# Two post-norm layers: K and V in token rows, a packed halo tile with paired column tiles, centred input, probabilities scaled on GpSimd

## What was changed

Tile 0 becomes a packed tile: 128 partitions by 128 columns, with the halo's 64 tokens twice, columns 0 to 127 in partitions 0 to 63 and 128 to 255 in the others. Products into it are two matmuls with 64 stationary columns each, one for either half of the partitions (wo0, halo_down, k1(0), v1(0)). Its layer norm joins the statistics of the two halves by two small copies. K is made in token rows like V (k1(w), by tile); the sum of squares is a DVE reduction, rope and scaling are done in rows, and turn_k transposes the result into k1_t; sums_k and spread_k on TensorE and square_sums_k on POOL are gone. The input of attn1 is only centred (`centre`): q and k don't depend on its scale but for the epsilon, which is scaled with the variance (rms_eps), v is multiplied by the norm's factor in its copy, and so is the residual in seed(2). probs is split: reciprocal on DVE (inverse_sums), product on POOL. The step lists and banks are new. The own tile's other products and everything after attn1 are the same.

The diff, cut to what is spoken of:

```diff
 FRONT_TENSOR = (
...
+    ("pv0", 0, 3), ("scores0", 1, 3), ("pv0", 1, 1), ("pv0", 1, 2), ("pv0", 1, 3), ("turn0", 0), ("turn0", 1),
+    ("prep_down", 0), ("at0", 0), ("at0", 1), ("wo0", 0, 0), ("wo0", 1, 0), ("wo0", 0, 1), ("wo0", 1, 1),
+    ("prep_down", 1), ("prep_down", 2), ("prep_down", 3), ("xt_first", 0, 0), ("xt_first", 1, 1), ("xt_first", 1, 0),
+    ("hada", 1), ("hada", 0),)
...
 FRONT_GPSIMD = (
...
+    ("tree_piece", 0, 0), ("tree_piece", 0, 2), ("tree_piece", 0, 3), ("tree_piece", 0, 1), ("tree_piece", 1, 1),
+    ("tree_piece", 1, 2), ("tree_piece", 1, 0), ("mask_halo", 0), ("tree_piece", 1, 3), ("tree_piece", 2, 1),
+    ("mask_halo", 1), ("tree_piece", 2, 0), ("tree_piece", 2, 3), ("tree_piece", 2, 2), ("ln_stats", 0, 0),
+    ("ln_stats", 0, 1), ("scale_down", 0), ("scale_down", 1), ("scale_down", 2), ("scale_down", 3),)
...
 TENSOR_ORDER = (
...
+    ("halo_down", 0), ("halo_down", 1), ("halo_down", 2), ("halo_down", 3), ("halo_down", 4), ("halo_down", 5),
+    ("xt", 1), ("halo_down", 6), ("halo_down", 7), ("q1", 0), ("k1", 1), ("q1", 1), ("xt", 0), ("q1", 2), ("k1", 0),
+    ("sums_q", 0), ("v1", 1), ("q1", 3), ("sums_q", 1), ("turn_k", 1), ("sums_q", 2), ("turn_k", 0), ("q1", 4),
+    ("scores1", 0), ("q1", 5), ("sums_q", 3), ("scores1", 1), ("v1", 0), ("sums_q", 4), ("scores1", 2), ("q1", 6),
+    ("sums_q", 5), ("scores1", 3), ("turn_p", 0), ("q1", 7), ("scores1", 4), ("turn_p", 1), ("turn_p", 2),
+    ("sums_q", 6), ("scores1", 5), ("pv1", 0), ("turn_p", 3), ("scores1", 6), ("out1", 0), ("sums_q", 7), ("pv1", 1),
+    ("scores1", 7), ("turn_p", 4), ("out1", 1), ("out1", 2), ("turn_p", 5), ("out1", 3), ("turn_p", 6), ("pv1", 2),
+    ("pv1", 3), ("turn_p", 7), ("out1", 4), ("out1", 5), ("pv1", 4), ("out1", 6), ("out1", 7),)
...
 VECTOR_ORDER = (
...
+    ("ln_stats", 1), ("ln_rows", 1), ("ln_stats", 0), ("rope_q", 0), ("rope_sum_q", 0), ("ln_rows", 0),
+    ("sums_k", 1), ("rope_k", 1), ("rope_sum_k", 1), ("sums_k", 0), ("rope_k", 0), ("eps_q", 0), ("rope_sum_k", 0),
+    ("scale_k", 1), ("scale_k", 0), ("rope_q", 1), ("eps_q", 1), ("rope_q", 2), ("eps_q", 2), ("rope_sum_q", 1),
+    ("rope_q", 3), ("bounds", 0), ("rope_sum_q", 2), ("eps_q", 3), ("rope_q", 4), ("bounds", 1), ("eps_q", 4),
+    ("rope_sum_q", 3), ("inverse_sums", 0), ("rope_sum_q", 4), ("bounds", 2), ("eps_q", 5), ("inverse_sums", 1),
+    ("rope_q", 5), ("bounds", 3), ("inverse_sums", 2), ("rope_q", 6), ("rope_sum_q", 5), ("bounds", 4),
+    ("inverse_sums", 3), ("rope_sum_q", 6), ("eps_q", 6), ("bounds", 5), ("rope_q", 7), ("inverse_sums", 4),
+    ("rope_sum_q", 7), ("bounds", 6), ("eps_q", 7), ("inverse_sums", 5), ("bounds", 7), ("inverse_sums", 6),
+    ("inverse_sums", 7),)
...
 GPSIMD_ORDER = (
...
+    ("ln_stats", 1), ("square_sums_q", 0), ("square_sums_q", 1), ("inverse_k", 1), ("inverse_k", 0),
+    ("square_sums_q", 2), ("inverse_q", 0), ("square_sums_q", 3), ("inverse_q", 1), ("ln_stats", 0),
+    ("square_sums_q", 4), ("inverse_q", 2), ("inverse_q", 3), ("square_sums_q", 5), ("inverse_q", 4), ("probs", 0),
+    ("square_sums_q", 6), ("probs", 1), ("probs", 2), ("inverse_q", 5), ("probs", 3), ("square_sums_q", 7),
+    ("inverse_q", 6), ("probs", 4), ("inverse_q", 7), ("probs", 5), ("probs", 6), ("probs", 7),)
...
                 products0[w] += 1
-                mm = nc.tensor.matmul(o[:, 0:C], a_t[:, kb, w * HALO:w * HALO + P], w_vo[:, kb, C:2 * C],
-                                      start=False, stop=products0[w] == KB, skip_group_check=True)
+                if w:
+                    mm = nc.tensor.matmul(o[:, 0:C], a_t[:, kb, HALO:NA], w_vo[:, kb, C:2 * C],
+                                          start=False, stop=products0[w] == KB, skip_group_check=True)
+                else:
+                    for h in range(2):
+                        mm = nc.tensor.matmul(o[h * HALO:(h + 1) * HALO, 0:P], a_t[:, kb, 0:HALO],
+                                              w_vo[:, kb, C + h * P:C + (h + 1) * P],
+                                              start=False, stop=products0[w] == KB, skip_group_check=True)
...
             def halo_down(i):
 
                 o, done = acc["y", 0]
-                mm = nc.tensor.matmul(o[:, 0:C], hid[:, i, 0:P], dn0[:, i, :], start=False,
-                                      stop=i == NI - 1, skip_group_check=True)
+                for h in range(2):
+                    mm = nc.tensor.matmul(o[h * HALO:(h + 1) * HALO, 0:P], hid[:, i, 0:HALO], dn0[:, i, h * P:(h + 1) * P],
+                                          start=False, stop=i == NI - 1, skip_group_check=True)
...
+            def k1(w):
+
+                load_wait(pe, "kv1")
+                emptied(pe, ("xt", 2, w))
+                o, done = claim(("k1", w), BANKS["k1"][w])
+                for kb in range(KB):
+                    if w:
+                        mm = nc.tensor.matmul(o, x2[:, kb, HALO:NA], w_kv1[:, kb, 0:KV * HD1], start=kb == 0, stop=kb == KB - 1)
+                    else:
+                        wk = w_kv1[:, kb, 0:KV * HD1].rearrange("p (z d m) -> p z d m", z=2, d=QUADS)
+                        for d in range(QUADS):
+                            mm = nc.tensor.matmul(o[d * HALO:(d + 1) * HALO, 0:C], x2[:, kb, 0:HALO], wk[:, :, d, :],
+                                                  start=kb == 0, stop=kb == KB - 1)
...
+            def turn_k(w):
+
+                pe.wait_ge(k_scaled[w], 1)
+                o, done = claim(("turn_k", w), BANKS["turn_k"][w])
+                for b in range(2 * QUADS if w else 2):
+                    mm = nc.tensor.transpose(o[:, b * P:(b + 1) * P], kn[w][:].rearrange("p z h i -> p (z h i)")[:, b * P:(b + 1) * P], ident)
+                mm.then_inc(done, 1)
...
                     emptied(act, ("pv0", w))
-                nc.scalar.copy(ps[:, 6 + w, 0:C], rows[:, w, :]).then_inc(seeded, 1)
+                o = ps[:, 6 + w, 0:C if w else P]
+                if layer == 2:
+                    act.wait_ge(ln_rstd, ln_no[1, 1])
...
-                nc.scalar.copy(v1r[:, w, :], o).then_inc(done, 1)
+                if w:
+                    nc.scalar.activation(v1r[HALO:P, 0, :], o[0:HALO, :], ACT.Copy, scale=rstd[0:HALO, 1:2])
+                    nc.scalar.activation(v1r[:, 1, :], o, ACT.Copy, scale=rstd[:, 1:2]).then_inc(done, 1)
+                else:
+                    nc.scalar.activation(v1r[0:HALO, 0, 0:C], o[0:HALO, 0:C], ACT.Copy, scale=rstd[0:HALO, 0:1])
+                    nc.scalar.activation(v1r[0:HALO, 0, C:2 * C], o[HALO:P, 0:C], ACT.Copy, scale=rstd[HALO:P, 0:1]).then_inc(done, 1)
...
-                link(nc.vector.bn_stats(stats[:, w, :], ps[:, 6 + w, 0:C]))
-                link(nc.vector.bn_aggr(mv[:, w, :], stats[:, w, :]))
+                if w:
+                    link(nc.vector.bn_stats(stats[:], ps[:, 7, 0:C]))
+                    link(nc.vector.bn_aggr(mv[:, 1, :], stats[:]))
+                else:
+                    link(nc.vector.bn_stats(stats_halo[:, 0, :], ps[:, 6, 0:P]))
+                    nc.vector.tensor_copy(stats_halo[0:HALO, 1, :], stats_halo[HALO:P, 0, :])
+                    link(nc.vector.tensor_copy(stats_halo[HALO:P, 1, :], stats_halo[0:HALO, 0, :]))
+                    link(nc.vector.bn_aggr(mv[:, 0, :], stats_halo[:].rearrange("p h s -> p (h s)")))
...
+            def centre(w):
+                o, done = take(dve, ("y", 1, w))
+                nc.vector.tensor_scalar(rows[w], o[:, 0:C if w else P], mv[:, w, 0:1], None, ALU.subtract).then_inc(done, 1)
+                link(nc.vector.tensor_scalar(rms_eps[:, w:w + 1], mv[:, w, 1:2], HD1 * RMS_EPS, LN_EPS * HD1 * RMS_EPS,
+                                             ALU.mult, ALU.add))
+
...
+                o, done = take(dve, ("k1", w))
+                heads = KV if w else 4
+                for a in range(2):
+                    last = nc.vector.tensor_tensor(parts_k[w][:, a], o[:, 0:heads * HD1].rearrange("p (z h i) -> p z h i", z=2, h=heads),
+                                                   rope_tab_k[:, w, a].rearrange("p z (h i) -> p z h i", h=1).to_broadcast(
+                                                       [P, 2, heads, HALF]), ALU.mult)
+                last.then_inc(done, 1)
+
+            def rope_sum_k(w):
+                emptied(dve, ("k1", w))
+                link(nc.vector.tensor_tensor(kr[w][:], parts_k[w][:, 0], parts_k[w][:, 1, ::-1], ALU.add))
+
+            def sums_k(w):
+                dve.wait_ge(k_squared[w], 1)
+                link(nc.vector.tensor_reduce(ss_k[w][:], squares_k[w][:].rearrange("p h z i -> p h (z i)"), AX.X, ALU.add))
+                nc.vector.tensor_scalar(ss_k[w][:], ss_k[w][:], rms_eps[:, w:w + 1], None, ALU.add).then_inc(k_eps[w], 1)
+
+            def scale_k(w):
+                dve.wait_ge(rk_done[w], 1)
+                heads = KV if w else 4
+                nc.vector.tensor_tensor(kn[w][:], kr[w][:],
```

(37 more changed lines are left out.)

300 lines of the change are left out of this document (133 added, 167 removed), and 15 rows, old and new, of tables (FRONT_TENSOR, TENSOR_ORDER).

## The program it belongs to

```
x = LN(x + attn0(x))   # 16 heads of 16; weights relu(q.k/4 + 0.1), causal, divided by their sum
x = LN(x + ffn0(x))    # signs and Hadamard transforms around silu(gate) * up and down, inter 1024
x = LN(x + attn1(x))   # 32 query heads on 8 key heads of 64: q, k = rope(rms_norm(.) * w)
                       # window of 64 tokens, softmax, then w_out (2048 to 256)
x = LN(x + ffn1(x))    # silu(gate) * up, down, hidden 1024
```

## Baseline

| | us |
|---|---|
| median of three runs (lowest, highest) | 124.78 (124.30, 124.88) |
| the profiled execution's own time | 124.19 |
| its span on the slowest core | 122.4 |
| TensorE, something in flight | 109.8 |
| DVE, ACT, POOL busy | 59.1, 54.1, 41.8 |

### One profiled run, no edit

One profiled execution on the slowest core, in us unless ns is written; L12 is line 12 of the kernel. 1 busy time (PEld: TensorE's weight loads), 2 busy tenths in 40 slices (PEclk: granted clock), 3 DMA queues, 4 the chain that ended last, 5 costly groups with the idle time before them and its releaser, 6 DMA issues.

```text
span 122.4 us, 2682 instructions; the slowest of 8 cores (120.7 to 122.4 us)
## 1 busy us (share of the span) xinstructions
PE 109.8 (90%) x991; PEld 80.2 (66%) x991; DVE 59.1 (48%) x200; ACT 54.1 (44%) x156; POOL 41.8 (34%) x49
## 2 busy tenths in 40 slices
PE   6999999996999899999999979978999989599950
PEld 2354564454574799977998769356877768299930
DVE  6005535452555134534398778388797620512231
ACT  4014453562838432152243326677787947122100
POOL 1000399999358300001223965825053000100010
PEclk9999999999999999999999996799999999999999
DMA  4999999999999981000000000000000000000001
GB/s 87 296 254 285 310 329 332 310 347 345 340 329 321 353 327 56 0 0 0 0 0 0 5 0 0 5 0 3 5 3 5 0 3 0 0 5 0 0 0 43
DMA packets 2461, 14.38 MB, mean 117 GB/s; under 512 B 272, under 2 KB 528, under 8 KB 1296
## 3 DMA queue, kind: packets, MB, share of 16 engines
q1 hardware_dynamic: 2448, 14.21, 36.2%
HBM read 14.08 MB, written 0.13 MB: 116 GB/s over the span
## 4 chain that ended last, share of the span: by engine, by line
PE 51%; issue 15%; POOL 12%; DMA 9%; DVE 5%; ACT 3%; SPq 1%; POOLq 1%; DVEq 0%; ACTq 0%
DMA down_tree<-in_down 9%; PE psum L526 9%; POOL down_tree L1067 9%; PE psum L559 7%; PE psum L658 6%; PE psum L620 4%; PE psum L584 4%; PE psum L545 3%; DVE scores_bounded L1022 3%; PE psum L537 2%; PE psum L643 2%; PE psum L572 2%; PE psum L629 2%; POOL weights_t L1075 2%; PE psum L470 2%
## 5 line engine op out<-in xcount | busy, mean ns | idle before, releaser
L1067 POOL TENSOR_TENSOR down_tree<-down_tree 128x512 f32<-128x512 f32 x12 | 15.0, 1274 | 13.5 <-DMA down_tree<-in_down 13.3
L1080 POOL TENSOR_TENSOR ln_rstd<-ln_var_eps,minus_half 128x1 f32<-128x1 f32 x6 | 3.3, 551 | 43.0 <-DVE ln_var_eps L917 42.9
L823 ACT ACTIVATE probs<-scores_bounded,minus_max 128x128 f32<-128x128 f32 x32 | 12.4, 390 | 2.4 <-DVE minus_max L1022 2.4
L1111 POOL TENSOR_TENSOR rms_inverse_q<-sums_q,minus_half 128x4 f32<-128x4 f32 x8 | 8.7, 1094 | 9.7 <-DVE sums_q L1013 9.7
L526 PE MATMUL psum<-x_t_hadamard,ug 128*128 128x192 f32 x64 | 11.5, 328 | 0.4 <-ACT x_t_hadamard L790 0.4
L898 DVE TENSOR_SCALAR weights_t<-psum 128x384 f32<-128x384 f32 (+1 forms) x16 | 7.7, 520 | 8.4 <-PE psum L417 8.4
L1022 DVE CUSTOM_DVE_ANT_0 scores_bounded<-psum,tables,rms_inverse_q 128x128 f32<-128x128 f32 x32 | 9.3, 347 | 4.8 <-PE psum L620 4.8
L751 ACT ACTIVATE weights_t<-psum,minus_threshold 128x384 f32<-128x384 f32 (+1 forms) x16 | 8.0, 551 | 8.2 <-PE psum L417 8.2
L526 PEld LDWEIGHTS psum<-x_t_hadamard,ug 128*128 128x128 f32 x64 | 10.6, 190 | 1.0 <-ACT x_t_hadamard L790 0.7
L559 PE MATMUL psum<-x_t_layer,w_q 128*128 128x128 f32 x64 | 9.2, 296 | 0.0
L658 PE MATMUL psum<-w_out,out_t 128*128 128x256 f32 x32 | 8.2, 389 | 0.6 <-ACT out_t L838 0.5
(11 more groups left out here) (119 smaller groups left out, 203.4 us busy)
## 6 DMA issues: line engine op xcount, KB each, us to landing
ug<-in_ug SPq DMA_DIRECT2D x2, 1024.0 KB, 15.9
w_q<-in_w_q SPq DMA_DIRECT2D x2, 1024.0 KB, 24.3
w_out<-in_wout SPq DMA_DIRECT2D x1, 2048.0 KB, 31.4
ug<-in_ug SPq DMA_DIRECT2D x1, 2048.0 KB, 16.9
x_t_and_w_qk<-in_first SPq DMA_DIRECT2D x2, 512.0 KB, 5.8
down_tree<-in_down SPq DMA_DIRECT2D x1, 1024.0 KB, 11.5
...
down<-in_down SPq DMA_DIRECT2D x1, 1024.0 KB, 32.7
```

The source lines that it names most:

```text
L823: e = nc.scalar.activation(pr[:, u % 3, r, :], sm[:, u % 3, r, :], ACT.Exp, bias=negm[:, u, r:r + 1], scale=-1.0, accum_out=psum1[:, u, r: ...
L1067: nc.gpsimd.tensor_tensor(o[:, :, z, :, cols], a[:, :, 0, :, cols], a[:, :, 1, :, cols], ALU.subtract if z else ALU.add).then_inc(tree_don ...
L1111: nc.gpsimd.tensor_tensor(rq[:, u, :], ss_q[:, u, :], half[:, 0:4], ALU.pow).then_inc(rq_done, 1)
```

## Expected

TensorE, in flight 90% of the span, was taken to bound most stages, GpSimd the front's joints. Savings of 0.4 (front), 1.5 (to scores1(0)) and 1.6 (head groups) make 3.5 from 124.19: 120.7 us, range 118.2 to 123.4.

## On the chip

New time over old: 0.9596, so faster.

The changed kernel takes 119.46 us (median of 4 runs, 119.23 to 119.63); the kernel before, run beside it, 124.54 (4 runs, 123.95 to 124.88). The ratio is 0.9596 with a 95% interval of 0.9551 to 0.964: 5.1 us faster, where 3.5 were forecast. The profiled execution of after took 119.54 us, that of before 124.19.

A forecast was written before the change was run, and what follows sets the result against it.

The forecast's parts named there:

- Front: Stage to 41 us, tree pieces to feed-forward: 0.4 us saved, bounds 0 and 0.9.
- in the time in which TensorE waits for the layer norm's rows: Front: prep_down(3) ahead of xt_first fills TensorE's wait, minus 0.86 on the path, about half kept by DVE and GpSimd norm steps.
- I take 0: Front: wo0 of the halo as column pairs ends earlier, partly offset by two more small DVE copies; no net gain.
- The earlier mask: Front: second mask after nine pieces instead of ten starts pv0(1, 2) 1.25 us earlier but gains nothing, bound 0 to 0.2.
- halo_down: Turn into second attention: paired column tiles at 0.27 a pair take 2.2 instead of 3.46 us, 1.3 saved.
- Centring: Before xt(1): rows ready about 0.75 us earlier without the power, but this wait is off the path either way.
- halo_down to scores1(0): Turn into second attention: scores1(0) at 69.8 against 71.33, 1.5 us saved, bounds 0.5 and 2.3.
- K arrives late: Rival: DVE's K chain puts scores1(0) at 71, total 121.9; chance 0.13, shared with a second clock loss.
- Head groups: From scores1(0): steps of 2.55 us, pass 29.4 against 31.1, 1.6 saved; bounds minus 1.5 and plus 4.5.
- the walk with every wait covered: Head groups: following the queues without any waits, the pass ends at 96.5.
- GpSimd bound: Rival, head groups: probs, inverse_q and square sums stretch steps to 3.8 us, total 126.2; chance 0.09.
- Clock: Head groups: core 6's lower clock cost about 1.6 us; a second such stretch with late K gives 123.5, shared chance 0.13.

The follow-up runs named there:

- m: d with both masks earlier on GpSimd (after five and eight tree pieces) and prep_down(3) behind xt_first again: 119.84 us; prep_down(0) to feed-forward 9.15.
- d: Changed kernel with wo0's order back, last xt_first in bank 1 and copied before sign_down(2): 119.45 us; prep_down(0) to feed-forward 9.48 against 9.99.
- experiment i: Changed kernel with one tree piece back ahead of the second mask_halo on GpSimd: 120.71 us; first tree piece to prep_down(0) unchanged at 17.60.
- experiment h: Changed kernel with the second attention's input fully normed again instead of centred: 120.38 us; halo_down to scores1(0) 14.50, +0.67.
- experiment j: Kernel before with only the product with the inverse sums moved to GpSimd: 125.13 us; scores1(0) to scores1(7) 21.88 against 21.15.
- experiment g: Changed kernel with the product with the inverse sums back on DVE: 121.83 us; scores1(0) to scores1(7) 18.61, +1.72.
- e: Changed kernel with halo_down's products issued so neighbours use the same half of the partitions: 121.75 us; halo_down to scores1(0) 15.18, +1.34.

## Looking back

### Why the forecast came out as it did

**Front: wrong, in sign.** The forecast saved 0.4; the stage lost 0.81. The step that failed is prep_down(3) "in the time in which TensorE waits for the layer norm's rows", of which half was to be kept. PE's timeline of before, core 0, shows how much waiting there was to fill:

```profile
38.93 0.34 PE L480 MATMUL psum<-early_constants,x_rows 64*128 64x64 f32 x2
39.42 0.44 PE L480 MATMUL psum<-early_constants,x_rows 128*128 128x128 f32 x2 [0.16 <-DVE x_rows L922]
```

0.16 us, for an operation of 0.86. Where it stands first it costs 0.33 (m against d). The rest of the loss I had at nothing: wo0's new order 0.20 ("I take 0"; DVE's first statistics start 3.54 us after prep_down(0), against 2.92 in d), and the bank of the last xt_first, 0.07 alone and up to 0.31 once wo0's order is back. The earlier mask gains nothing, as forecast, and experiment i shows it. What I missed there is the first mask: it now stands after seven pieces, before after six, and TensorE waits for it. PE's timeline, core 0 of after:

```profile
25.45 0.86 PE L438 MATMUL psum<-weights_t,v_and_ones 128*32 128x192 f32 x16 [1.40 <-POOL weights_t L1118]
```

The tree chain of GpSimd hides this as long as the clock holds.

**halo_down: right, 2.1 us against 2.2.** The two rows are 1.46 (59.11 less 57.65) and 0.62. pv1's row was the right neighbour; its 0.27 a pair was a little high for six pairs in 1.46.

**Centring: wrong.** "This wait is off the path either way" fell; experiment h prices it at 0.67. I had placed x_rows with the power at 57.65 and TensorE at 57.15, that is 0.5 late, and still wrote that it was off the path. The two numbers stood one sentence apart and were not compared. The sum did not suffer, since it took TensorE's time and the centring is part of the change.

**halo_down to scores1(0): 2.0 against 1.5.** The halo's part, first halo_down to q1(0), fell from 3.87 (core 0) to 2.45, and q1(0) to scores1(0) from 11.98 to 11.38, with q1(5) moved out of it. TensorE's sum for it was 11.8, with 1.0 for each q1, where three in a row take 2.68. The forecast then took 69.8, earlier than the 70.05 of its own TensorE path, and gave no reason beyond "interleaved": the stage came out earlier still only because that term was oversized. DVE's chain was 8.0 and took 7.94 (61.74 to 69.68), and the reduction that had no row took 0.69, against 0.65. turn_k waits 0.39 for it: DVE does bound this stage by a little, the rival "K arrives late" without its delay.

**Head groups: right in mechanism, too small.** Steps of 2.41 against 2.55, the tail 10.95 against 11.5, the pass 27.85 against 29.4. Of the 1.55, TensorE's work was 26.17 instead of 26.9, 0.7, and idle 1.66 instead of 2.5, 0.85. probs took 1.07 instead of 1.2. Both terms were mis-sized, the idle time more: the walk with every wait covered gives 96.5 - 69.8 = 26.7, and the truth lay between it and the 29.4 taken, a little nearer to the walk.

**GpSimd bound: did not happen.** It is busy 13.60 of 16.88 us, its longest product is 1.20 in this window, and experiment j shows where a wait for it can come from: the order of the queue, with the product ready 1.7 us before it starts. For the size of the product, the rows show 1.07 against DVE's 0.69, 1.55 times. The Trainium skill, "GPSIMD Engine Reference", Engine selection, has about twice; by it a product would take 1.4 us (an estimate, twice the 0.69), and GpSimd's work in this stretch (five products, 1.09 each on core 0) would be 15.2 instead of 13.6 us. The trace does not agree with the factor for this shape.

**Clock: half seen.** I kept the loss of 1.6 in the forecast, as a risk on either side. In the old order 7 of 24 core profiles lost it in this stage (2 of before, 4 of its second profile, 1 of j: 22.98 against 21.88). In the new order, in after and ten experiments, 0 of 88 did. In the old order every core waits 0.85 to 0.89 us before scores1(1) and again before a later one; on all seven the clock fell behind one of these, 0.9 us later on two and 2.4 to 3.0 us later on five. Now the longest wait there is 0.43 (core 0). That the waits are the cause is not shown: experiment g, in the new order, has such a wait on every core, and none of its eight lost the clock in this stage. PE's timeline of g, core 0:

```profile
79.28 0.70 PE L627 MATMUL psum<-k_t,roped_q 32*64 32x128 f32 x32 [0.89 <-DVE minus_max L1068]
```

The stages save 4.16 and the timed medians 5.1; the remaining 0.9 fits to a clock loss that no longer decides the slowest core, but landing moves single times by more, and no run here separates the two.

**Feed-forward to halo_down, +0.09.** Not forecast. It appears in every run of the new kernel, with the overlap (after) and without it (e), and so belongs to the turn from full to 64-column products: from the last full product's row to the first halo_down are 0.60 us (56.85 to 57.45, core 0), in before 0.51 (56.39 to 56.90). The Trainium skill, "TensorEngine Tiling (Array Packing)", Key Properties, says that changing the mode drains the engine; by these rows the change costs about 0.1 us here, and no run shows how much of it is the drain.

Together: 3.5, less 1.2 in the front and 0.1 in the feed-forward, plus 0.5 in the turn and 1.45 in the pass (3.05 against 1.6), is 4.15, the stages' 4.16. The total came within its range in part because misses of both signs cancel.

### What to carry to other kernels

Mark the start of the same few operations on every core, and compare stage by stage: it told 0.1 us apart here, where the total moves by a microsecond with landing and clock. When a stage gets shorter, compare again everything that was "just hidden" in it with its new length: the norm's power cost nothing before, where TensorE had no wait for the rows, and 0.67 after. A move of work from a busy engine to an idle one paid here only with an order of the queues that gives it time: the same product on GpSimd cost 0.85 in one order and was worth 1.72 in the other.
